# Statistics of the second pair on ScalarE, and three orders of a step, in a fused GroupNorm, Hadamard and 1x1-convolution kernel

## The chip, the cores and the metric

One Trainium2 chip, one core. The metric is the device time of one execution in microseconds, the median of several; lower is better. Engine names are those of the profile: PE is TensorE, PEld its weight loads, DVE VectorE, ACT ScalarE, POOL GpSimd, SP the engine that issues the DMAs.

## What is computed

The input x is (16, 192, 56, 56) float32. Cut to what matters:

```python
def gn(v):                # GroupNorm, 32 groups of 6 channels, over 56*56 positions
    v = v.reshape(16, 32, 6, 56, 56)
    return ((v - mean(v)) / sqrt(var(v) + 1e-5)).reshape(16, 192, 56, 56)

def hadamard(v):          # channels padded from 192 to 256, times H, cut to 192
    return (pad(v) @ H)[:192]

def mlp(v):               # per position, over the 192 channels
    h = gelu(layernorm(W1 v + b1) * g1 + beta1)
    h = gelu(layernorm(W2 h + b2) * g2 + beta2)
    return W3 h + b3

x1 = x + hadamard(gn(x))
out = x1 + mlp(gn(x1))
```

## The kernel before

Two images make a pair; channels 0 to 127 of the two images are blocks 0 and 1, channels 128 to 191 of both share the 128 partitions of block 2. A pair is cut into six units of 512 positions (48 units in all, the leftover 64 positions of each pair are gathered into one more, at place 44). A unit's float32 values are split into fp16 high and low parts: ScalarE makes the high part, VectorE the low one (for the GELU outputs GpSimd). A GroupNorm needs the statistics of a whole pair before its first unit can be scaled, so bn_stats of x run 14 units ahead of the first convolution, and the Hadamard product, the residual and the statistics of x1 seven units ahead. The prologue does all of that for pair 0; then 51 steps follow, and step g calls, on each engine in a fixed order, layer 1 of unit g, layer 2 of unit g-1, layer 3 of unit g-2 and the work ahead. Steps 0 to 3 have more of the work ahead than later ones, by FIRST_STATS, FIRST_H and FIRST_XS.

Of the kernel before, what the change touches and what calls it, by code (L numbers as in the profile page):

```python
# [6 lines left out]
F32, F16 = mybir.dt.float32, mybir.dt.float16  # L7
# [34 lines left out]
FIRST_XS = {0: (-1, 6), 1: (7, 8), 2: (-1, 9), 3: (10, 11)}  # L42
FIRST_STATS = {0: (36, 36), 1: (36, 46), 2: (46, 46), 3: (46, 54)}
NL = N + 1
# [57 lines left out]
def build(nc, x, weights, biases, params, consts, out):  # L102
    ctx = ExitStack()
    with ctx:
        def sb(name, shape, dt):
            return ctx.enter_context(nc.sbuf_tensor(name, shape, dt))
# [41 lines left out]
        bn = [sb(f"bn{n}", [128, 2, 3, U + 1, BND], F32) for n in (1, 2)]  # L148
        gst = [sb(f"gst{n}", [128, 2, 4], F32) for n in (1, 2)]
        gsq_ch = sb("gsq_ch", [128, 4], F32)  # L150
        gsq = sb("gsq", [128, 4], F32)
# [42 lines left out]
        s_bn = [sem("bn_stats_x"), sem("bn_stats_x1")]  # L194
        s_gst = sem("gn_stats_ready")
        s_gred = sem("gn_reduced")
        s_gread = sem("gn_psum_read")
# [140 lines left out]
        def _(pe):  # L338
# [216 lines left out]
            def transposes(g, n, h):  # L555
# [16 lines left out]
                if h == 1:  # L572
                    last.then_inc(s_tp[n], 1)
                    held["tp1"] = s_ge[n], done + 2

            def step(g):
                group(g, 0, 0)
                transposes(g - 2, 1, 1)
                h_ab(h_unit(g, 0))
                group(g, 0, 1)  # L580
                h_c(h_unit(g, 0))
                h_left(h_unit(g, 0))
                gn_means(gn2_pair(g), 1)
                gn_means(gn1_pair(g), 0)
                group(g - 1, 1, 0)
                transposes(g, 0, 0)
                l3_ab(g - 2)
                group(g - 1, 1, 1)
                transposes(g, 0, 1)
                w1_shift(gn2_pair(g))  # L590
                h_shift(h_shift_pair(g))
                l3_c(g - 2)
                h_ab(h_unit(g, 1))
                h_c(h_unit(g, 1))
                transposes(g - 1, 1, 0)
                h_left(h_unit(g, 1))

# [13 lines left out]
            pe.wait_ge(s_ones, 1)  # L611
            run(step)


        @block.scalar
        def _(act):
# [63 lines left out]
            def gelu_hi(g, n, h):  # L680
# [8 lines left out]
                nc.scalar.activation(ge_hi[n][:, g % 2, PART[h], :], ge[n][:, PART[h], :], ACT.Copy).then_inc(s_ge_hi[n], 1)  # L689

            def step(g):
                squares(g, 0, 0, 0)
                squares(g, 0, 0, 1)
                gelu(g - 2, 1, 1)
                gelu_hi(g - 2, 1, 1)
                squares(g, 0, 1, 0)
                squares(g, 0, 1, 1)
                scaled_hi(xs_unit(g, 0), 0)
                split_left(g)
                scaled_hi(xs_unit(g, 0), 1)  # L700
                scaled_hi(xs_unit(g, 0), 2)
                squares(g - 1, 1, 0, 0)
                split_x1(unit_at(g + 1), 0)
                gelu(g, 0, 0)
                split_x1(unit_at(g + 1), 1)
                squares(g - 1, 1, 0, 1)
                gelu_hi(g, 0, 0)
                scaled_hi(xs_unit(g, 1), 0)
                split_x1(unit_at(g + 1), 2)
                squares(g - 1, 1, 1, 0)  # L710
                scaled_hi(xs_unit(g, 1), 1)
                squares(g - 1, 1, 1, 1)
                gelu(g, 0, 1)
                scaled_hi(xs_unit(g, 1), 2)
                gelu_hi(g, 0, 1)
                gelu(g - 1, 1, 0)
                gelu_hi(g - 1, 1, 0)
# [14 lines left out]
            def first_hi(c):  # L732
# [9 lines left out]
                nc.scalar.activation(xs_at(xs_hi, c, wide(c)), xs32[:, c % 2, :, 0:wide(c)], ACT.Copy).then_inc(s_xs_hi, 3)  # L742

            act.wait_ge(s_small, 32)
            act.wait_ge(s_cload, 32)
# [8 lines left out]
            nc.scalar.activation(w3st, w3st, ACT.Copy, scale=W_SCALE).then_inc(s_wcen, 1)  # L754
            weights_hi(2)
            for b in range(3):
                split_x1(0, b)
            run(step)


        @block.gpsimd
        def _(pool):
# [16 lines left out]
            def gelu_lo(g, n, h):  # L779
                if not 0 <= g < NL:  # L780
# [3 lines left out]
                                        ALU.subtract).then_inc(s_ge_lo[n], 1)  # L784

            def step(g):
                rstd(g, 0, 0)
                gelu_lo(g - 2, 1, 1)
                rstd(g, 0, 1)
                groupnorm_rstd(gn2_pair(g), 1)  # L790
                groupnorm_rstd(gn1_pair(g), 0)
                rstd(g - 1, 1, 0)
                gelu_lo(g, 0, 0)
                rstd(g - 1, 1, 1)
                gelu_lo(g, 0, 1)
                gelu_lo(g - 1, 1, 0)
# [17 lines left out]
            groupnorm_rstd(0, 1)  # L814
            run(step)


        @block.vector
        def _(dve):
# [47 lines left out]
            def stats_x(blocks):  # L867

                for a, b in (divmod(i, 3) for i in blocks):
                    if a >= N:  # L870
                        continue
                    if b == 0:
                        dve.wait_ge(s_load[a % U], 48 * (a // U + 1))
                    ins = nc.vector.bn_stats(bn[0][:, (a // U) % 2, b, a % U, :], xcols(a, b))  # L874
                    if a % U == U - 1:
                        ins = nc.vector.bn_stats(bn[0][:, (a // U) % 2, b, U, :], xleft(a, b))
                    if b == 2:
                        ins.then_inc(s_bn[0], 1)

            def stats_part(g, i):  # L880
                first, end = FIRST_STATS.get(g, (3 * (g + STATS_AHEAD), 3 * (g + STATS_AHEAD + 1)))
                stats_x(range(first + (end - first) * i // 3, first + (end - first) * (i + 1) // 3))

            def first_stats(g):
                if g == 0:
                    stats_x(range(25, 36))

# [55 lines left out]
            def gn_stats(q, n):  # L943
# [3 lines left out]
                dve.wait_ge(s_bn[n], U * (q + 1))  # L947
                for b in range(2):
                    nc.vector.bn_aggr(gst[n][:, :, b], bn[n][:, q % 2, b, :, :].rearrange("p u s -> p (u s)"))
                for i in range(2):  # L950
# [6 lines left out]
                do(nc.vector.tensor_tensor(gsq_ch[:, :], gst[n][:, 0, :], gst[n][:, 0, :], ALU.mult))  # L957
                nc.vector.tensor_tensor(gst[n][:, 1, :], gst[n][:, 1, :], gsq_ch[:, :], ALU.add).then_inc(s_gst, 1)

# [110 lines left out]
            def final_c(g):  # L1070
# [4 lines left out]
                nc.vector.scalar_tensor_tensor(out=block, in0=hl[:, 0, 0:UT], scalar=1.0 / W_SCALE, in1=block, op0=ALU.mult, op1=ALU.add).then_inc(s_fin, 1)  # L1075

            def step(g):
                stats_part(g, 0)
                first_stats(g)
                stats_part(g, 1)  # L1080
                stats_part(g, 2)
                gn_stats(gn2_pair(g), 1)
                gn_stats(gn1_pair(g), 0)
                residual(h_unit(g, 0), 0)
                normalise(g, 0, 0)
                residual(h_unit(g, 0), 1)
                stats_x1(h_unit(g, 0), 0)
                residual(h_unit(g, 0), 2)
                gn_var(gn2_pair(g), 1)
                stats_x1(h_unit(g, 0), 1)  # L1090
                split_left_lo(g)
                residual_left(h_unit(g, 0))
                scaled_lo(xs_unit(g, 0), 0)
                gn_var(gn1_pair(g), 0)
                scaled_lo(xs_unit(g, 0), 1)
                gn_shift(gn2_pair(g), 1)
                normalise(g, 0, 1)
                scaled_lo(xs_unit(g, 0), 2)
                x1_split_lo(unit_at(g + 1), 0)
                x1_split_lo(unit_at(g + 1), 1)  # L1100
                final_ab(g - 2)
                normalise(g - 1, 1, 0)
                gn_shift(gn1_pair(g), 0)
                x1_split_lo(unit_at(g + 1), 2)
                gn_w1_bias(gn2_pair(g))
                gn_h_bias(h_shift_pair(g))
                stats_x1(h_unit(g, 0), 2)
                final_c(g - 2)
                scaled_lo(xs_unit(g, 1), 0)
                scaled_lo(xs_unit(g, 1), 1)  # L1110
                normalise(g - 1, 1, 1)
                residual(h_unit(g, 1), 0)
                residual(h_unit(g, 1), 1)
                stats_x1(h_unit(g, 1), 0)
                stats_x1(h_unit(g, 1), 1)
                residual(h_unit(g, 1), 2)
                residual_left(h_unit(g, 1))
                scaled_lo(xs_unit(g, 1), 2)
                stats_x1(h_unit(g, 1), 2)

# [18 lines left out]
            gn_stats(0, 1)  # L1139
            stats_x(range(18, 21))  # L1140
            gn_var(0, 1)
            stats_x(range(21, 23))
            gn_shift(0, 1)
            stats_x(range(23, 25))
            gn_w1_bias(0)
            for b in range(3):
                x1_split_lo(0, b)
            run(step)


def run(step):
    for g in range(NL + 2):
        step(g)

# [77 lines left out]
```

## Time and profile before

| what | value |
| --- | --- |
| time, median of 3 | 953.49 us (949.47 to 953.74) |
| profiled execution, its own time | 953.4 us |
| its span | 951.6 us |
| TensorE clock granted, mean | 0.969 |
| busy: PE, DVE, ACT, POOL | 839.3, 799.7, 811.4, 579.4 us |

The span in 40 slices of 23.8 us, each digit the busy share in tenths, the clock in tenths of full speed:

```profile
PE   0637779899999999999999999999999999988975
DVE  7799799999999999999999999999897878554522
ACT  0735777789998998899989999899899998999972
PEclk9976798999999999999999999999999999999997
```

The prologue ends near 72 us, in the fourth slice. From about 200 to 780 us all three engines are at 90% or more of every slice nearly throughout; after that VectorE has less to do, as no work ahead is left. The two costliest bn_stats groups, of x (L874) and of x1 (L918), with their count, busy time, mean time of one and the idle time before them:

```profile
L918 DVE BATCH_NORM_STATS2 bn<-X 128x6 f32<-128x512 f32 x144 | 98.1, 684 | 0.2
L874 DVE BATCH_NORM_STATS2 bn<-X 128x6 f32<-128x512 f32 x144 | 90.5, 677 | 3.0 <-DMA X<-x 2.9
```

### The profile page before, as it was taken

To read this page: it belongs to the slowest core of one execution; us is meant where nothing else is said; L and a number is where in the kernel's file an instruction comes from. 1 tells how busy PE (TensorE), PEld (TensorE's weight loads), DVE (VectorE), ACT (ScalarE), POOL (GpSimd) and SP (SyncE) were. 2 spreads that over 40 slices of the span, in tenths; PEclk is the share of its full clock that TensorE was granted. 3 is DMA by queue.
4 is the path that set the end of the run, shared out by engine and by line. 5 is a ranking of instruction groups with operands and counts; after the bars stand their busy time and mean duration, and the time that the engine had idled before them with its cause. 6 is when DMAs were issued, how large, how long until landed. Compare 5 with 4: busy or idle time off the path is not lost.

```text
span 951.6 us, 22193 instructions
## 1 busy us (share of the span) xinstructions
PE 839.3 (88%) x8345; PEld 556.7 (58%) x8345; DVE 799.7 (84%) x1413; ACT 811.4 (85%) x2390; POOL 579.4 (61%) x420
## 2 busy tenths in 40 slices
PE   0637779899999999999999999999999999988975
PEld 0215546566666666666666666666666666666652
DVE  7799799999999999999999999999897878554522
ACT  0735777789998998899989999899899998999972
POOL 0543455457666676676766766667567675767671
PEclk9976798999999999999999999999999999999997
DMA  9643022223323333233332423323112131212122
GB/s 292 194 116 92 1 68 67 73 68 101 104 68 105 101 105 101 72 102 104 101 105 67 128 78 96 103 74 105 34 40 68 34 95 40 72 35 68 34 67 67
DMA packets 52090, 81.99 MB, mean 86 GB/s; under 512 B 14608, under 2 KB 14736, under 8 KB 51856
## 3 DMA queue, kind: packets, MB, share of 16 engines
q1 hardware_dynamic: 51984, 80.58, 28.0%
q8 instruction: 67, 1.10, 0.5%
q14 instruction: 39, 0.32, 0.1%
HBM read 41.23 MB, written 39.32 MB: 85 GB/s over the span
## 4 chain that ended last, share of the span: by engine, by line
DVE 39%; ACT 31%; PE 15%; POOL 7%; issue 5%; SPq 1%; DMA 1%; POOLq 0%; ACTq 0%
ACT z L659 10%; DVE z L1052 7%; ACT ge L671 7%; ACT ge_hi L689 5%; DVE X L901 5%; DVE xs_lo L892 5%; POOL ge_lo L783 5%; DVE bn L918 4%; DVE bn L874 4%; DVE x_lo L1034 4%; ACT x_hi L636 3%; ACT ge L676 3%; PE tm L551 3%; ACT xs_hi L625 2%; DVE X L1067 2%
## 5 line engine op out<-in xcount | busy, mean ns | idle before, releaser
L783 POOL TENSOR_TENSOR ge_lo<-ge,ge_hi 128x512 f16<-128x512 f32 x196 | 321.4, 1650 | 105.7 <-ACT ge_hi L689 105.7
L775 POOL TENSOR_TENSOR rs<-ssq,neg_half 128x4 f32<-128x4 f32 x196 | 224.5, 1145 | 190.4 <-ACT z L659 190.0
L659 ACT ACTIVATE z<-tm 128x194 f32<-128x194 f32 x784 | 250.5, 338 | 57.6 <-PE tm L551 55.8
L1052 DVE TENSOR_TENSOR z<-tm,rs 128x768 f32<-128x768 f32 x196 | 186.0, 949 | 46.5 <-POOL rs L775 44.6
L689 ACT ACTIVATE ge_hi<-ge 128x512 f16<-128x512 f32 x196 | 166.5, 849 | 4.5
L659 ACT ACTIVATION_READ_ACCUMULATOR z<-tm 128x1 f32 x784 | 167.5, 214 | 0.0
L671 ACT ACTIVATE ge<-tp,par 128x512 f32<-128x512 f32 x196 | 154.7, 789 | 11.7 <-PE tp L563 11.4
L901 DVE SCALAR_TENSOR_TENSOR X<-hl,h_bias,X 128x512 f32<-128x512 f32 x138 | 101.9, 741 | 42.3 <-PE hl L407 42.1
L563 PE MATMUL tp<-cst,z 128*128 128x128 f32 x784 | 122.6, 280 | 7.6 <-ACT ge L671 5.9
L636 ACT ACTIVATE x_hi<-X,gscale 128x512 f16<-128x512 f32 x144 | 105.2, 732 | 21.9 <-DVE gshift L990 21.9
L1034 DVE SCALAR_TENSOR_TENSOR x_lo<-X,gscale,x_hi 128x512 f16<-128x512 f32 x144 | 103.6, 744 | 5.1 <-ACT x_hi L636 5.0
L563 PEld LDWEIGHTS tp<-cst,z 128*128 128x128 f32 x784 | 86.8, 143 | 29.8 <-issue 24.2
L918 DVE BATCH_NORM_STATS2 bn<-X 128x6 f32<-128x512 f32 x144 | 98.1, 684 | 0.2
L551 PE MATMUL tm<-w_hi,ge_hi 128*128 128x192 f16 x392 | 98.3, 251 | 0.0
L551 PE MATMUL tm<-w_lo,ge_hi 128*128 128x192 f16 x392 | 97.2, 248 | 0.0
L551 PE MATMUL tm<-w_hi,ge_lo 128*128 128x192 f16 x392 | 97.1, 248 | 0.0
L551 PE MATMUL tm<-w_hi,x_hi 128*128 128x192 f16 x384 | 96.9, 252 | 0.0
L551 PE MATMUL tm<-w_lo,x_hi 128*128 128x192 f16 x384 | 95.9, 250 | 0.0
L551 PE MATMUL tm<-w_hi,x_lo 128*128 128x192 f16 x384 | 95.8, 250 | 0.0
L892 DVE SCALAR_TENSOR_TENSOR xs_lo<-X,gscale,xs_hi 128x512 f16<-128x512 f32 (+1 forms) x129 | 95.0, 761 | 0.1
L874 DVE BATCH_NORM_STATS2 bn<-X 128x6 f32<-128x512 f32 x144 | 90.5, 677 | 3.0 <-DMA X<-x 2.9
L625 ACT ACTIVATE xs_hi<-X,gscale 128x512 f16<-128x512 f32 (+1 forms) x129 | 86.1, 740 | 5.0 <-DVE gscale L981 4.7
(170 smaller groups left out, 1875.4 us busy)
## 6 DMA issues: line engine op xcount, KB each, us to landing
out<-X SPq DMA_DIRECT2D x48, 512.0 KB, 2.9
X<-x SPq DMA_DIRECT2D x40, 512.0 KB, 4.0
out<-X SPq DMA_DIRECT2D x98, 128.0 KB, 3.0
X<-x SPq DMA_DIRECT2D x80, 128.0 KB, 4.0
X<-x SPq DMA_DIRECT2D x8, 576.0 KB, 4.6
X<-x SPq DMA_DIRECT2D x16, 144.0 KB, 4.7
X<-weights SPq DMA_DIRECT2D x1, 1024.0 KB, 10.6
out<-X SPq DMA_DIRECT2D x8, 64.0 KB, 2.9
```

Of the source, the lines that this page charges most:

```text
L551: last = nc.tensor.matmul(dst[:, i, k * TW:k * TW + C], tokens(act, slice(0, 128), i, k), w[:, 3 * i, :], start=False, stop=(r == 2), skip ...
L563: last = nc.tensor.transpose(tp[:, 0, i * HALF + k * TT:i * HALF + (k + 1) * TT], z[n][:, 2 * h + k, at:at + 128], ident[0:TT, 0:TT])
L659: last = nc.scalar.activation(z[n][:, 2 * h + k, i * TW:(i + 1) * TW], tm[h][:, i, k * TW:(k + 1) * TW], ACT.Square, scale=float(C) ** -0. ...
L671: nc.scalar.activation(ge[n][:, 2 * h:2 * h + 2, :], tp[:, 0, 0:2 * HALF].rearrange("p (b t) -> p b t", b=2), ACT.Gelu, bias=par[:, 4 * n ...
L689: nc.scalar.activation(ge_hi[n][:, g % 2, PART[h], :], ge[n][:, PART[h], :], ACT.Copy).then_inc(s_ge_hi[n], 1)
L775: nc.gpsimd.tensor_tensor(rs[n][:, 2 * h:2 * h + 2, :], ssq[n][:, 2 * h:2 * h + 2, :], neg_half[0:TT, 0:4].rearrange("p (i k) -> p i k", i=2),
L783: nc.gpsimd.tensor_tensor(ge_lo[n][:, g % 2, PART[h], :], ge[n][:, PART[h], :], ge_hi[n][:, g % 2, PART[h], :], ALU.subtract).then_inc(s_g ...
L892: ins = nc.vector.scalar_tensor_tensor(out=xs_at(xs_lo, a, wide(a))[:, b, :], in0=xcols(a, b, wide(a)), scalar=scale1(a // U, b), in1=xs_a ...
L901: nc.vector.scalar_tensor_tensor(out=xcols(a, b), in0=tp[:, 0, 0:UT] if b == 2 and a < U else hl[:, b % 2, 0:UT], scalar=h_bias[:, (a // U ...
L918: ins = nc.vector.bn_stats(bn[1][:, (a // U) % 2, b, a % U, :], xcols(a, b))
L1034: ins = nc.vector.scalar_tensor_tensor(out=x1_lo[:, a % 2, b, :], in0=xcols(a, b), scalar=scale2(a // U, b), in1=x1_hi[:, a % 2, b, :], op ...
L1052: nc.vector.tensor_tensor(z[n][:, 2 * h:2 * h + 2, 0:2 * C].rearrange("p k (i o) -> p i k o", i=2), tm[h][:, :, 0:2 * TW].rearrange("p i ( ...
```

## The change

For pair 1, the statistics of blocks 0 and 1 of x no longer come from bn_stats on VectorE. ScalarE passes over each block in two halves of 1568 elements, once with Copy and once with Square, and accumulates the mean and the mean square (`moments`); three of the four pairs of passes stand before split_x1 of unit 0, the fourth behind it. Block 2 stays with bn_stats, and gn_stats of pair 1 adds ScalarE's two halves. The statistics of pair 2 are spread over steps 0 to 3 as 7, 4, 3 and 4 blocks (before: 0, 10, 0 and 8; step 0 also had 11 of pair 1), in six pieces a step. Steps 0 to 5 run the order `first`, steps 6 to 41 `step`, steps 42 to 50 `last`. `last` is left out below: it is the step without the calls that have no argument there; against the old order ScalarE's split_x1 comes before and between the squares of layer 2, its split_left behind them, and VectorE's final_c and split_left_lo come later.

```diff
--- before.py
+++ after.py
@@ -40,7 +40,7 @@
 STATS_AHEAD = 2 * U + 2
 FIRST_H = {1: (6, -1), 2: (7, 8), 3: (9, -1), 4: (10, 11)}
 FIRST_XS = {0: (-1, 6), 1: (7, 8), 2: (-1, 9), 3: (10, 11)}
-FIRST_STATS = {0: (36, 36), 1: (36, 46), 2: (46, 46), 3: (46, 54)}
+FIRST_STATS = {0: (36, 43), 1: (43, 47), 2: (47, 50), 3: (50, 54)}
 NL = N + 1
 DPOS = 44
 LEFT_SPLIT = {DPOS - 3: (0, 1, 2), DPOS - 2: (3, 4, 5), DPOS - 1: (6, 7)}
@@ -147,6 +147,7 @@
         rs = [sb(f"rs{n}", [TT, K, 2], F32) for n in (1, 2)]
         bn = [sb(f"bn{n}", [128, 2, 3, U + 1, BND], F32) for n in (1, 2)]
         gst = [sb(f"gst{n}", [128, 2, 4], F32) for n in (1, 2)]
+        acc = sb("acc", [128, 2, 2, 2], F32)
         gsq_ch = sb("gsq_ch", [128, 4], F32)
         gsq = sb("gsq", [128, 4], F32)
         gmu = sb("gmu", [128, 2, 4], F32)
@@ -193,6 +194,7 @@
         s_left_hi, s_left_lo = sem("leftovers_hi_ready"), sem("leftovers_lo_ready")
         s_bn = [sem("bn_stats_x"), sem("bn_stats_x1")]
         s_gst = sem("gn_stats_ready")
+        s_acc = sem("pair1_moments_ready")
         s_gred = sem("gn_reduced")
         s_gread = sem("gn_psum_read")
         s_gvar = sem("gn_var_ready")
@@ -573,6 +575,28 @@
                     last.then_inc(s_tp[n], 1)
                     held["tp1"] = s_ge[n], done + 2
 
+            def first(g):
+                group(g, 0, 0)
+                h_ab(h_unit(g, 0))
+                transposes(g - 2, 1, 1)
+                group(g, 0, 1)
+                h_c(h_unit(g, 0))
+                h_left(h_unit(g, 0))
+                gn_means(gn2_pair(g), 1)
+                gn_means(gn1_pair(g), 0)
+                group(g - 1, 1, 0)
+                transposes(g, 0, 0)
+                l3_ab(g - 2)
+                group(g - 1, 1, 1)
+                transposes(g, 0, 1)
+                w1_shift(gn2_pair(g))
+                h_shift(h_shift_pair(g))
+                l3_c(g - 2)
+                h_ab(h_unit(g, 1))
+                transposes(g - 1, 1, 0)
+                h_c(h_unit(g, 1))
+                h_left(h_unit(g, 1))
+
             def step(g):
                 group(g, 0, 0)
                 transposes(g - 2, 1, 1)
@@ -590,10 +614,19 @@
                 w1_shift(gn2_pair(g))
                 h_shift(h_shift_pair(g))
                 l3_c(g - 2)
-                h_ab(h_unit(g, 1))
-                h_c(h_unit(g, 1))
                 transposes(g - 1, 1, 0)
-                h_left(h_unit(g, 1))
+
+            def last(g):
...
 
             pe.wait_ge(s_cload, 32)
             pe.wait_ge(s_fill, 1)
@@ -609,7 +642,7 @@
             w1_shift(0)
             pe.wait_ge(s_wlo, 3)
             pe.wait_ge(s_ones, 1)
-            run(step)
+            run(first, step, last)
 
 
         @block.scalar
@@ -688,30 +721,77 @@
                         act.wait_ge(s_l3, 2 * (g - 1))
                 nc.scalar.activation(ge_hi[n][:, g % 2, PART[h], :], ge[n][:, PART[h], :], ACT.Copy).then_inc(s_ge_hi[n], 1)
 
+            def first(g):
+                split_left(g)
+                squares(g, 0, 0, 0)
+                squares(g, 0, 0, 1)
+                gelu(g - 2, 1, 1)
+                squares(g, 0, 1, 0)
+                squares(g, 0, 1, 1)
+                gelu_hi(g - 2, 1, 1)
+                scaled_hi(xs_unit(g, 0), 0)
+                scaled_hi(xs_unit(g, 0), 1)
+                scaled_hi(xs_unit(g, 0), 2)
+                squares(g - 1, 1, 0, 0)
+                split_x1(unit_at(g + 1), 0)
+                split_x1(unit_at(g + 1), 1)
+                gelu(g, 0, 0)
+                squares(g - 1, 1, 0, 1)
+                split_x1(unit_at(g + 1), 2)
+                gelu_hi(g, 0, 0)
+                scaled_hi(xs_unit(g, 1), 0)
+                scaled_hi(xs_unit(g, 1), 1)
+                gelu(g, 0, 1)
+                squares(g - 1, 1, 1, 0)
+                squares(g - 1, 1, 1, 1)
+                scaled_hi(xs_unit(g, 1), 2)
+                gelu(g - 1, 1, 0)
+                gelu_hi(g, 0, 1)
+                gelu_hi(g - 1, 1, 0)
+
             def step(g):
+                squares(g, 0, 0, 0)
+                squares(g, 0, 0, 1)
+                gelu(g - 2, 1, 1)
+                gelu_hi(g - 2, 1, 1)
+                scaled_hi(xs_unit(g, 0), 0)
+                squares(g, 0, 1, 0)
+                squares(g, 0, 1, 1)
+                scaled_hi(xs_unit(g, 0), 1)
+                split_left(g)
+                scaled_hi(xs_unit(g, 0), 2)
+                squares(g - 1, 1, 0, 0)
+                split_x1(unit_at(g + 1), 0)
+                squares(g - 1, 1, 0, 1)
+                split_x1(unit_at(g + 1), 1)
+                gelu(g, 0, 0)
+                split_x1(unit_at(g + 1), 2)
+                gelu_hi(g, 0, 0)
+                squares(g - 1, 1, 1, 0)
+                squares(g - 1, 1, 1, 1)
+                gelu(g, 0, 1)
+                gelu_hi(g, 0, 1)
+                gelu(g - 1, 1, 0)
+                gelu_hi(g - 1, 1, 0)
+
+            def last(g):
...
@@ -740,6 +820,23 @@
                     act.wait_ge(s_h, 2 * (c - 1))
                 act.wait_ge(s_xs32, c)
                 nc.scalar.activation(xs_at(xs_hi, c, wide(c)), xs32[:, c % 2, :, 0:wide(c)], ACT.Copy).then_inc(s_xs_hi, 3)
+
+            def moments(b, part):
+
+
+                unused = ge_hi + ge_lo
+                if b == 0 and part == 0:
+                    for u in range(U):
+                        act.wait_ge(s_load[u], 96)
+                for k in range(2):
+                    at = SLOT + b * BLK + k * (HW // 2)
+                    done = 4 * b + 2 * part + k
+                    if done >= 4:
+                        act.wait_ge(s_acc, done - 3)
+                    nc.scalar.activation(unused[done % 4][:, :, :, :].rearrange("p a b t -> p (a b t)")[:, 0:HW // 2],
+                                         X[:, at:at + HW // 2], (ACT.Copy, ACT.Square)[part],
+                                         scale=float(HW) ** (-1, -0.5)[part],
+                                         accum_out=acc[:, part, b, k:k + 1]).then_inc(s_acc, 1)
 
             act.wait_ge(s_small, 32)
             act.wait_ge(s_cload, 32)
@@ -753,9 +850,13 @@
                 weights_hi(n)
             nc.scalar.activation(w3st, w3st, ACT.Copy, scale=W_SCALE).then_inc(s_wcen, 1)
             weights_hi(2)
+            moments(0, 0)
+            moments(0, 1)
+            moments(1, 0)
             for b in range(3):
                 split_x1(0, b)
-            run(step)
+            moments(1, 1)
+            run(first, step, last)
 
 
         @block.gpsimd
@@ -783,12 +884,34 @@
                 nc.gpsimd.tensor_tensor(ge_lo[n][:, g % 2, PART[h], :], ge[n][:, PART[h], :], ge_hi[n][:, g % 2, PART[h], :],
                                         ALU.subtract).then_inc(s_ge_lo[n], 1)
 
+            def first(g):
+                rstd(g, 0, 0)
+                rstd(g, 0, 1)
+                groupnorm_rstd(gn2_pair(g), 1)
+                gelu_lo(g - 2, 1, 1)
+                groupnorm_rstd(gn1_pair(g), 0)
+                rstd(g - 1, 1, 0)
+                gelu_lo(g, 0, 0)
+                rstd(g - 1, 1, 1)
+                gelu_lo(g, 0, 1)
+                gelu_lo(g - 1, 1, 0)
+
             def step(g):
                 rstd(g, 0, 0)
                 gelu_lo(g - 2, 1, 1)
+                groupnorm_rstd(gn2_pair(g), 1)
                 rstd(g, 0, 1)
-                groupnorm_rstd(gn2_pair(g), 1)
+                rstd(g - 1, 1, 0)
+                gelu_lo(g, 0, 0)
                 groupnorm_rstd(gn1_pair(g), 0)
+                rstd(g - 1, 1, 1)
+                gelu_lo(g, 0, 1)
+                gelu_lo(g - 1, 1, 0)
+
+            def last(g):
...
@@ -812,7 +935,7 @@
             pool.wait_ge(s_whi, 3)
             nc.gpsimd.tensor_tensor(w3_lo[:, :, :], w3st, w3_hi[:, :, :], ALU.subtract).then_inc(s_wlo, 1)
             groupnorm_rstd(0, 1)
-            run(step)
+            run(first, step, last)
 
 
         @block.vector
@@ -867,9 +990,9 @@
             def stats_x(blocks):
 
                 for a, b in (divmod(i, 3) for i in blocks):
-                    if a >= N:
+                    if a >= N or a // U == 1 and b < 2:
                         continue
-                    if b == 0:
+                    if b == 0 or a // U == 1:
                         dve.wait_ge(s_load[a % U], 48 * (a // U + 1))
                     ins = nc.vector.bn_stats(bn[0][:, (a // U) % 2, b, a % U, :], xcols(a, b))
                     if a % U == U - 1:
@@ -877,13 +1000,9 @@
                     if b == 2:
                         ins.then_inc(s_bn[0], 1)
 
-            def stats_part(g, i):
+            def stats_part(g, i, parts=3):
                 first, end = FIRST_STATS.get(g, (3 * (g + STATS_AHEAD), 3 * (g + STATS_AHEAD + 1)))
-                stats_x(range(first + (end - first) * i // 3, first + (end - first) * (i + 1) // 3))
-
-            def first_stats(g):
-                if g == 0:
-                    stats_x(range(25, 36))
+                stats_x(range(first + (end - first) * i // parts, first + (end - first) * (i + 1) // parts))
 
             def scaled_lo(a, b):
                 if not 0 <= a < N:
@@ -945,8 +1064,10 @@
                     return
                 do = chain(q, n, 0)
                 dve.wait_ge(s_bn[n], U * (q + 1))
-                for b in range(2):
-                    nc.vector.bn_aggr(gst[n][:, :, b], bn[n][:, q % 2, b, :, :].rearrange("p u s -> p (u s)"))
+                moments = q == 1 and n == 0
+                if not moments:
+                    for b in range(2):
+                        nc.vector.bn_aggr(gst[n][:, :, b], bn[n][:, q % 2, b, :, :].rearrange("p u s -> p (u s)"))
                 for i in range(2):
                     last = nc.vector.bn_aggr(gst[n][lower[i], :, 2 + i],
                                              bn[n][lower[i], q % 2, 2, :, :].rearrange("p u s -> p (u s)"))
@@ -955,7 +1076,13 @@
 
                     do(nc.vector.tensor_tensor(gst[n][:, 0, :], gst[n][:, 0, :], b3, ALU.subtract))
                 do(nc.vector.tensor_tensor(gsq_ch[:, :], gst[n][:, 0, :], gst[n][:, 0, :], ALU.mult))
-                nc.vector.tensor_tensor(gst[n][:, 1, :], gst[n][:, 1, :], gsq_ch[:, :], ALU.add).then_inc(s_gst, 1)
+                squares = nc.vector.tensor_tensor(gst[n][:, 1, :], gst[n][:, 1, :], gsq_ch[:, :], ALU.add)
+                if moments:
+                    link(squares)
+                    dve.wait_ge(s_acc, 8)
+                    nc.vector.tensor_tensor(gst[0][:, :, 0:2], acc[:, :, :, 0], acc[:, :, :, 1], ALU.add).then_inc(s_gst, 1)
+                else:
+                    squares.then_inc(s_gst, 1)
 
             def gn_var(q, n):
                 if q is None:
@@ -1074,49 +1201,96 @@
                 block = left[:, 2, :] if g == DPOS else xcols(unit_at(g), 2)
                 nc.vector.scalar_tensor_tensor(out=block, in0=hl[:, 0, 0:UT], scalar=1.0 / W_SCALE, in1=block, op0=ALU.mult, op1=ALU.add).then_inc(s_fin, 1)
 
+            def first(g):
+                stats_part(g, 0, 6)
+                stats_part(g, 1, 6)
+                stats_part(g, 2, 6)
+                stats_part(g, 3, 6)
+                gn_stats(gn2_pair(g), 1)
+                stats_part(g, 4, 6)
+                stats_part(g, 5, 6)
+                gn_stats(gn1_pair(g), 0)
+                residual(h_unit(g, 0), 0)
+                residual_left(h_unit(g, 0))
+                residual(h_unit(g, 0), 1)
+                normalise(g, 0, 0)
+                split_left_lo(g)
+                gn_var(gn2_pair(g), 1)
+                stats_x1(h_unit(g, 0), 0)
+                stats_x1(h_unit(g, 0), 1)
+                residual(h_unit(g, 0), 2)
+                normalise(g, 0, 1)
+                gn_shift(gn2_pair(g), 1)
+                scaled_lo(xs_unit(g, 0), 0)
+                scaled_lo(xs_unit(g, 0), 1)
+                gn_var(gn1_pair(g), 0)
+                x1_split_lo(unit_at(g + 1), 0)
+                x1_split_lo(unit_at(g + 1), 1)
+                scaled_lo(xs_unit(g, 0), 2)
+                final_ab(g - 2)
+                stats_x1(h_unit(g, 0), 2)
+                normalise(g - 1, 1, 0)
+                gn_w1_bias(gn2_pair(g))
+                x1_split_lo(unit_at(g + 1), 2)
+                gn_shift(gn1_pair(g), 0)
+                scaled_lo(xs_unit(g, 1), 0)
+                gn_h_bias(h_shift_pair(g))
+                final_c(g - 2)
+                scaled_lo(xs_unit(g, 1), 1)
+                scaled_lo(xs_unit(g, 1), 2)
+                residual(h_unit(g, 1), 0)
+                residual(h_unit(g, 1), 1)
+                normalise(g - 1, 1, 1)
+                residual(h_unit(g, 1), 2)
+                stats_x1(h_unit(g, 1), 0)
+                stats_x1(h_unit(g, 1), 1)
+                residual_left(h_unit(g, 1))
+                stats_x1(h_unit(g, 1), 2)
+
             def step(g):
                 stats_part(g, 0)
-                first_stats(g)
                 stats_part(g, 1)
                 stats_part(g, 2)
                 gn_stats(gn2_pair(g), 1)
                 gn_stats(gn1_pair(g), 0)
                 residual(h_unit(g, 0), 0)
+                residual(h_unit(g, 0), 1)
                 normalise(g, 0, 0)
-                residual(h_unit(g, 0), 1)
                 stats_x1(h_unit(g, 0), 0)
                 residual(h_unit(g, 0), 2)
                 gn_var(gn2_pair(g), 1)
                 stats_x1(h_unit(g, 0), 1)
+                gn_var(gn1_pair(g), 0)
                 split_left_lo(g)
+                scaled_lo(xs_unit(g, 0), 0)
                 residual_left(h_unit(g, 0))
-                scaled_lo(xs_unit(g, 0), 0)
-                gn_var(gn1_pair(g), 0)
                 scaled_lo(xs_unit(g, 0), 1)
                 gn_shift(gn2_pair(g), 1)
+                scaled_lo(xs_unit(g, 0), 2)
                 normalise(g, 0, 1)
-                scaled_lo(xs_unit(g, 0), 2)
                 x1_split_lo(unit_at(g + 1), 0)
                 x1_split_lo(unit_at(g + 1), 1)
                 final_ab(g - 2)
                 normalise(g - 1, 1, 0)
+                stats_x1(h_unit(g, 0), 2)
+                gn_h_bias(h_shift_pair(g))
+                x1_split_lo(unit_at(g + 1), 2)
                 gn_shift(gn1_pair(g), 0)
+                gn_w1_bias(gn2_pair(g))
+                normalise(g - 1, 1, 1)
+                final_c(g - 2)
+
+            def last(g):
...
 
             fills()
             layer_biases()
@@ -1137,20 +1311,21 @@
             for b in range(3):
                 stats_x1(U - 1, b)
             gn_stats(0, 1)
-            stats_x(range(18, 21))
+            stats_x(range(18, 24))
             gn_var(0, 1)
-            stats_x(range(21, 23))
+            stats_x(range(24, 30))
             gn_shift(0, 1)
-            stats_x(range(23, 25))
+            stats_x(range(30, 36))
             gn_w1_bias(0)
             for b in range(3):
                 x1_split_lo(0, b)
-            run(step)
-
-
-def run(step):
+            run(first, step, last)
+
+
+def run(first, step, last):
+
     for g in range(NL + 2):
-        step(g)
+        (first if g < U else last if g >= N - U else step)(g)
 
 
 def blocks5(m):
```

## Rows read from the trace of the kernel before

**Rows 1.** Chain of waits, 60 to 200 us: start us, us, what.

```profile
72.13 5.35 DVE bn L874 x9
...
80.62 1.72 PE hl L357 x8
...
90.38 5.95 DVE bn L874 x10
...
134.91 3.56 DVE bn L874 x6
```

**Rows 2.** Timeline of ScalarE, 44 to 84 us: start us, us, instruction [idle before].

```profile
43.64 1.48 ACT L742 ACTIVATE xs_hi<-X 128x1536 f16<-128x1536 f32 x1 [0.73 <-PE tp L424]
...
67.26 1.95 ACT L636 ACTIVATE x_hi<-X,gscale 128x512 f16<-128x512 f32 x3 [12.53 <-DVE gshift L990]
```

**Rows 3.** Stretches: PE, PEld, DVE, ACT, POOL busy us, granted clock, DMA share, GB/s.

```profile
100.00:120.00 20.00, 16.21 (x144) 12.28 (x145) 13.32 (x20) 16.39 (x48) 10.50 (x8) 0.80 0.00 1
...
400.00:500.00 100.00, 97.62 (x1004) 65.98 (x1003) 95.40 (x168) 95.07 (x286) 69.15 (x50) 1.00 0.32 98
```

More of the change, by code:

```diff
@@ L592, in step @@
                 l3_c(g - 2)
-                h_ab(h_unit(g, 1))
-                h_c(h_unit(g, 1))
                 transposes(g - 1, 1, 0)
-                h_left(h_unit(g, 1))
+            def last(g):
+                group(g, 0, 0)
+                transposes(g - 2, 1, 1)
+                group(g, 0, 1)
+                group(g - 1, 1, 0)
+                transposes(g, 0, 0)
+                l3_ab(g - 2)
+                group(g - 1, 1, 1)
+                transposes(g, 0, 1)
+                l3_c(g - 2)
+                transposes(g - 1, 1, 0)
             pe.wait_ge(s_cload, 32)
@@ L697, in step @@
                 squares(g, 0, 1, 1)
-                scaled_hi(xs_unit(g, 0), 0)
+                split_x1(unit_at(g + 1), 0)
+                split_x1(unit_at(g + 1), 1)
+                squares(g - 1, 1, 0, 0)
+                split_x1(unit_at(g + 1), 2)
                 split_left(g)
[L700 to L703, printed above, removed]
                 gelu(g, 0, 0)
-                split_x1(unit_at(g + 1), 1)
                 squares(g - 1, 1, 0, 1)
                 gelu_hi(g, 0, 0)
-                scaled_hi(xs_unit(g, 1), 0)
-                split_x1(unit_at(g + 1), 2)
                 squares(g - 1, 1, 1, 0)
-                scaled_hi(xs_unit(g, 1), 1)
                 squares(g - 1, 1, 1, 1)
                 gelu(g, 0, 1)
-                scaled_hi(xs_unit(g, 1), 2)
                 gelu_hi(g, 0, 1)
@@ L788, in step @@
                 gelu_lo(g - 2, 1, 1)
+                groupnorm_rstd(gn2_pair(g), 1)
                 rstd(g, 0, 1)
-                groupnorm_rstd(gn2_pair(g), 1)
+                rstd(g - 1, 1, 0)
+                gelu_lo(g, 0, 0)
                 groupnorm_rstd(gn1_pair(g), 0)
+                rstd(g - 1, 1, 1)
+                gelu_lo(g, 0, 1)
+                gelu_lo(g - 1, 1, 0)
+            def last(g):
+                rstd(g, 0, 0)
+                gelu_lo(g - 2, 1, 1)
+                rstd(g, 0, 1)
                 rstd(g - 1, 1, 0)
@@ L1102, in step @@
                 normalise(g - 1, 1, 0)
+                stats_x1(h_unit(g, 0), 2)
+                gn_h_bias(h_shift_pair(g))
+                x1_split_lo(unit_at(g + 1), 2)
                 gn_shift(gn1_pair(g), 0)
+                gn_w1_bias(gn2_pair(g))
+                normalise(g - 1, 1, 1)
+                final_c(g - 2)
+            def last(g):
+                normalise(g, 0, 0)
+                normalise(g, 0, 1)
+                x1_split_lo(unit_at(g + 1), 0)
+                x1_split_lo(unit_at(g + 1), 1)
+                split_left_lo(g)
+                final_ab(g - 2)
+                normalise(g - 1, 1, 0)
                 x1_split_lo(unit_at(g + 1), 2)
-                gn_w1_bias(gn2_pair(g))
-                gn_h_bias(h_shift_pair(g))
-                stats_x1(h_unit(g, 0), 2)
+                normalise(g - 1, 1, 1)
                 final_c(g - 2)
[L1109 to L1119, printed above, removed]
             fills()
```

## The prediction

> The change acts first where the second pair's statistics hold up the start. There VectorE is the engine that ends last: between 72 and 78 us the chain of waits runs through nine bn_stats, between 90 and 96 us through ten, at 135 us through six more [rows 1]. Fourteen bn_stats leave VectorE (twelve blocks of units 6 to 11 and two leftovers), about 0.6 us each, 8.4 us. ScalarE gets eight passes over 1568 elements instead; a copy of 1536 took 1.48 us, so with the reads of the accumulators they take about 13 us, and six of the eight fit into the 12.5 us in which ScalarE waits before 67.26 us [rows 2]. The last two end near 72.5 us, before its next work, so they cost nothing.
>
> On the path: in step 0 the group means' matmuls, which start at 80.62 us [rows 1], can start about 1.6 us earlier and are then held by TensorE's first groups. Step 1 has four blocks where ten stood (-3.6 us), step 2 gets three that it had not (+1.8 us), step 3 has four in place of eight (-2.4 us). That is 5.8 us. The order of the first steps may give 2 us more, as VectorE is busy only 13.32 of 20 us between 100 and 120 us [rows 3].
>
> In the regular steps no work is removed, only reordered; TensorE, VectorE and ScalarE are busy 97.6, 95.4 and 95.1 us of 100 there [rows 3]. I put 1.5 us on that, over some 36 steps. The last steps hang on a loop through all engines whose order stays, so 0. Sum: 5.8 + 2 + 1.5 = 9.3 us, 953.5 - 9.3 = 944.2 us.
>
> The strongest way to the other side: with all three engines nearly full, the later normalise and GELU of the regular step cost 0.4 us in each of 36 steps, 14.4 us, against 5.8 us won, and the time is 962 us.
>
> I predict 944 us, 8 times in 10 between 934 and 956 us; faster by over 0.5% 0.66, within 0.5% 0.19, slower 0.15.

## The result, and the profile after

| what | before | after |
| --- | --- | --- |
| time, median (runs of both on the same chip, four each) | 952.2 us (949.47 to 953.74) | 937.94 us (936.34 to 938.82) |
| profiled execution's own time, span | 953.4, 951.6 us | 938.82, 937.0 us |
| TensorE clock granted, mean | 0.969 | 0.983 |
| busy: PE, DVE, ACT, POOL | 839.3, 799.7, 811.4, 579.4 us | 827.6, 788.2, 820.8, 559.9 us |

After over before is 0.9847, 95% interval 0.9823 to 0.9871: 14.3 us less. The forecast was 944 us.

The slices of the span after, as before: busy tenths, and the granted clock.

```profile
PE   0546889899999999999999999999999999888975
DVE  6798899899999999999999999999988878554522
ACT  0787879699998999899989999899989989999972
PEclk9986999999999999999999999999999999999998
```

The groups of bn_stats after; L997 is the line that was L874. Twelve of its instructions are gone, and two of the small ones for leftovers (0.21 us each, 24 before and 22 after).

```profile
L1037 DVE BATCH_NORM_STATS2 bn<-X 128x6 f32<-128x512 f32 x144 | 97.5, 683 | 0.0
...
L997 DVE BATCH_NORM_STATS2 bn<-X 128x6 f32<-128x512 f32 x132 | 83.5, 679 | 5.3 <-DMA X<-x 5.2
```

Two stretches after, in the columns of [rows 3]. Between 100 and 120 us VectorE is busy 3.5 us longer than before, and the granted clock is 1.00 where it was 0.80.

```profile
100.00:120.00 20.00, 15.66 (x163) 10.62 (x161) 16.79 (x24) 18.40 (x56) 12.24 (x10) 1.00 0.01 2
...
400.00:500.00 100.00, 98.01 (x1004) 65.79 (x1004) 96.25 (x171) 95.20 (x287) 65.11 (x50) 1.00 0.31 96
```

VectorE's timeline after, 72 to 95 us (start us, us, instruction, idle before and what ended it). The eleven blocks in a row of step 0 are seven, the ten of step 1 [rows 1] are four; the pieces of a step stand back to back, so each step still has one lump, only smaller. The four blocks end so early that VectorE waits 0.96 us for the Hadamard product.

```profile
74.09 4.25 DVE L997 BATCH_NORM_STATS2 bn<-X 128x6 f32<-128x512 f32 x7
...
79.82 0.96 DVE L1179 TENSOR_TENSOR z<-tm,rs 128x768 f32<-128x768 f32 x1 [0.30 <-POOL rs L876]
82.39 0.96 DVE L1179 TENSOR_TENSOR z<-tm,rs 128x768 f32<-128x768 f32 x1 [1.60 <-POOL rs L876]
...
90.19 2.47 DVE L997 BATCH_NORM_STATS2 bn<-X 128x6 f32<-128x512 f32 x4
93.62 1.41 DVE L1020 SCALAR_TENSOR_TENSOR X<-hl,h_bias,X 128x512 f32<-128x512 f32 x2 [0.96 <-PE hl L409]
```

ScalarE's timeline after, 54 to 82 us (the reads of the accumulators left out). The passes over 1568 elements take 1.49 us each; the last ends at 74.14 us, and ScalarE then still waits 2.77 us for TensorE.

```profile
62.63 1.49 ACT L836 ACTIVATE ge_hi<-X 128x1568 f16<-128x1568 f32 x1
64.12 1.49 ACT L836 ACTIVATE ge_hi<-X 128x1568 f16<-128x1568 f32 x1
69.31 1.95 ACT L669 ACTIVATE x_hi<-X,gscale 128x512 f16<-128x512 f32 x3 [3.60 <-DVE gshift L1117]
71.16 1.49 ACT L836 ACTIVATE ge_lo<-X 128x1568 f16<-128x1568 f32 x1
72.65 1.49 ACT L836 ACTIVATE ge_lo<-X 128x1568 f16<-128x1568 f32 x1
77.00 0.33 ACT L692 ACTIVATE z<-tm 128x194 f32<-128x194 f32 x1 [2.77 <-PE tm L553]
```

**A yardstick for all runs.** final_ab runs once in every step from 2 on, so its starts mark the steps. The prologue's end moves by itself: VectorE's x_lo of unit 0 starts at 70.06 us before and at 72.11 us after, and between 69.55 and 73.97 us in all traces of this case, as the first loads land sooner or later (the last of VectorE's first bn_stats, which wait for them, starts at 20.03 us before and at 22.06 us after). So the table counts the first steps from there: (start of final_ab in step 7) less (start of x_lo of unit 0), against the kernel before. The next columns are what steps 7 to 41 and 41 to 50 take against before. Each row is one profiled execution; the time is the median of the timed runs. The regular steps repeat closely: the five kernels that have VectorE's new regular order unchanged win 4.0 to 4.2 us there. The first steps are less sure: that of the statistics alone was the slowest of its four executions, with a granted clock of 0.974 where the other three had 0.979.

| kernel | to step 7 | steps 7 to 41 | steps 41 to 50 | time, ratio to before |
| --- | --- | --- | --- | --- |
| after | -11.3 | -4.0 | 0.0 | 937.94 us, 0.9847 |
| the orders alone | -1.0 | -4.2 | -0.2 | 948.32 us, 0.9955 |
| the statistics alone | -8.3 | -0.1 | 0.0 | 945.49 us, 0.9924 |
| after, ScalarE's regular order old | -11.1 | -4.0 | -0.1 | 937.91 us, 0.985 |
| after, VectorE's regular order old | -10.7 | +1.2 | +1.0 | 945.21 us, 0.9924 |
| after, pair 2's statistics in the old places | -3.9 | -4.1 | -0.6 | 947.17 us, 0.993 |
| after, final_c ahead of the last normalise | -11.4 | -1.6 | 0.0 | 941.67 us, 0.9874 |
| the orders and the new places, no passes on ScalarE | -5.4 | -4.1 | -0.3 | 946.83 us, 0.994 |

For the kernel after the parts sum to its span: 2.05 (later loads) - 11.3 - 4.0 - 1.3 (the very end, told below) = -14.6 us.

### The profile page after: what moved, and what is told of

Its sections match the earlier page's. It is cut to its first block, busy times and chain, and to the rows that moved or that the text cites. A ratio compares the mean times of both kernels' runs of the same rounds, so it can differ in the third digit from the quotient of the medians.

```text
span 937.0 us, 22198 instructions
## 1 busy us (share of the span) xinstructions
PE 827.6 (88%) x8345; PEld 549.7 (59%) x8345; DVE 788.2 (84%) x1398; ACT 820.8 (88%) x2406; POOL 559.9 (60%) x420
## 4 chain that ended last, share of the span: by engine, by line
PE 46%; DVE 33%; ACT 10%; POOL 6%; issue 2%; DMA 1%; SPq 1%; POOLq 0%; ACTq 0%
PE tm L553 12%; DVE z L1179 7%; PE tm L548 6%; DVE X L1020 6%; PE tp L565 5%; DVE xs_lo L1011 4%; DVE bn L1037 4%; POOL ge_lo L884 4%; PE hl L467 4%; ACT z L692 3%; PE hl L404 3%; PE tm L542 3%; DVE bn L997 2%; DVE x_lo L1161 2%; PE tp L572 2%; PE hl L490 2%
## 5 line engine op out<-in xcount | busy, mean ns | idle before, releaser
L876 POOL TENSOR_TENSOR rs<-ssq,neg_half 128x4 f32<-128x4 f32 x196 | 205.8, 1050 | 148.5 <-ACT z L692 146.6
L1020 DVE SCALAR_TENSOR_TENSOR X<-hl,h_bias,X 128x512 f32<-128x512 f32 x138 | 98.7, 741 | 38.1 <-PE hl L409 37.8
L565 PE MATMUL tp<-cst,z 128*128 128x128 f32 x784 | 120.6, 276 | 8.0 <-ACT ge L704 6.9
L1037 DVE BATCH_NORM_STATS2 bn<-X 128x6 f32<-128x512 f32 x144 | 97.5, 683 | 0.0
L553 PE MATMUL tm<-w_lo,x_hi 128*128 128x192 f16 x384 | 95.4, 249 | 0.0
L553 PE MATMUL tm<-w_hi,x_lo 128*128 128x192 f16 x384 | 95.4, 249 | 0.0
L1011 DVE SCALAR_TENSOR_TENSOR xs_lo<-X,gscale,xs_hi 128x512 f16<-128x512 f32 (+1 forms) x129 | 91.8, 754 | 1.7 <-ACT xs_hi L658 1.4
L658 ACT ACTIVATE xs_hi<-X,gscale 128x512 f16<-128x512 f32 (+1 forms) x129 | 88.8, 732 | 5.0 <-DVE gscale L1108 5.0
L997 DVE BATCH_NORM_STATS2 bn<-X 128x6 f32<-128x512 f32 x132 | 83.5, 679 | 5.3 <-DMA X<-x 5.2
```

The lines of the kernel that those rows point to most:

```text
L553: last = nc.tensor.matmul(dst[:, i, k * TW:k * TW + C], tokens(act, slice(0, 128), i, k), w[:, 3 * i, :], start=False, stop=(r == 2), skip ...
L565: last = nc.tensor.transpose(tp[:, 0, i * HALF + k * TT:i * HALF + (k + 1) * TT], z[n][:, 2 * h + k, at:at + 128], ident[0:TT, 0:TT])
L876: nc.gpsimd.tensor_tensor(rs[n][:, 2 * h:2 * h + 2, :], ssq[n][:, 2 * h:2 * h + 2, :], neg_half[0:TT, 0:4].rearrange("p (i k) -> p i k", i=2),
L1011: ins = nc.vector.scalar_tensor_tensor(out=xs_at(xs_lo, a, wide(a))[:, b, :], in0=xcols(a, b, wide(a)), scalar=scale1(a // U, b), in1=xs_a ...
L1020: nc.vector.scalar_tensor_tensor(out=xcols(a, b), in0=tp[:, 0, 0:UT] if b == 2 and a < U else hl[:, b % 2, 0:UT], scalar=h_bias[:, (a // U ...
L1037: ins = nc.vector.bn_stats(bn[1][:, (a // U) % 2, b, a % U, :], xcols(a, b))
```

## Experiments

**The orders alone** (`orders_only`), to tell what the first steps win by order from what they win by the statistics.

```diff
-FIRST_STATS = {0: (36, 43), 1: (43, 47), 2: (47, 50), 3: (50, 54)}
+FIRST_STATS = {0: (36, 36), 1: (36, 46), 2: (46, 46), 3: (46, 54)}
...
-            moments(0, 0)
...
-                moments = q == 1 and n == 0
+                moments = False
...
-                    if a >= N or a // U == 1 and b < 2:
+                    if a >= N:
...
+                if g == 0:
+                    stats_x(range(25, 36))
```

Cut: all four calls of moments go, the last addition stands at the head of VectorE's `first`, and the prologue's ranges of stats_x are the old ones again.

> The three orders are kept, the statistics of pair 1 go back to VectorE (bn_stats in the prologue and in step 0, and the old distribution over steps 0 to 3). Theory A: the early gain (about 9 to 10 us by step 7 in the trace) is mostly VectorE's fourteen bn_stats and their placement, worth 6 to 8 us; then this kernel keeps 1 to 3 us of the early gain and the 4 us of the regular steps, and takes 945 to 947 us. Theory B: the early gain is mostly the order of the first steps, which lets VectorE and ScalarE fill their waits; then this kernel takes 938 to 942 us. Either way the regular steps should take as long as in the kernel after (about 0.8 us less in a round of six steps than before).

Measured: 948.32 us (946.62 to 950.83), ratio 0.9955 (0.994 to 0.997). The first steps keep 1.0 us, the regular steps all of theirs. Theory A stands, B falls; the time lies 1.3 us above what A gave.

**The statistics alone** (`stats_only`): on every engine `first`, `step` and `last` hold the old order. One place of many, in TensorE's `first`:

```diff
             def first(g):
                 group(g, 0, 0)
+                transposes(g - 2, 1, 1)
                 h_ab(h_unit(g, 0))
-                transposes(g - 2, 1, 1)
...
```

> ScalarE's passes for pair 1 and the new distribution of the statistics are kept, all 51 steps run the order of before on every engine. Theory A (statistics): 944 to 946 us, 6 to 8 us under before, all of it won by step 7. Theory B (order of the first steps): 948 to 951 us. If the two parts add, its gain and that of the orders alone sum to about 14.5 us; if the order of the first steps was made for the statistics in their new place, the sum is well under that.

Measured: 945.49 us (944.43 to 947.36), ratio 0.9924 (0.99 to 0.9948), 8.3 us won in the first steps. Theory A again. With the orders' 1.0 us that makes 9.3 us of 11.3 in the traces. By the medians the two kernels won 6.7 and 3.9 us, 10.6 of 14.3. Both ways 2 to 4 us seem to come only with both parts, but each ratio is uncertain by 1.5 to 2.5 us, so that is not certain.

**ScalarE's and VectorE's regular orders** (`act_step_old`, `dve_step_old`), each set back by itself in the kernel after.

```diff
             def step(g):   # ScalarE: the body of before
...
-                scaled_hi(xs_unit(g, 0), 0)
                 squares(g, 0, 1, 0)
                 squares(g, 0, 1, 1)
+                scaled_hi(xs_unit(g, 0), 0)
...
             def step(g):   # VectorE, in the other kernel: the body of before
...
                 gn_shift(gn1_pair(g), 0)
                 x1_split_lo(unit_at(g + 1), 2)
...
                 final_c(g - 2)
...
                 normalise(g - 1, 1, 1)
...
```

> The kernel after, with ScalarE's regular order (steps 6 to 41) as before. If the 4 us that the regular steps win (0.8 us in a round of six) come from ScalarE's order (scaled_hi ahead of the second squares, in time in which ScalarE waited for TensorE), they are lost: 942 us. If they come from VectorE's order, the time stays at 938 us.

> The kernel after, with VectorE's regular order (steps 6 to 41) as before. If the 4 us of the regular steps come from VectorE's order (both residuals in a row, final_c behind the last normalise), they are lost: 942 us. If they come from ScalarE's order, the time stays at 938 us. Both this and the run with ScalarE's old order at 942 us would say that the two orders are of use only together.

Measured: with ScalarE's old order 937.91 us (937.34 to 940.04), the same as after. With VectorE's old order 945.21 us (944.6 to 947.66), 7.3 us more; in the trace, steps 7 to 41 take 5.2 us more, of which 4.0 was the win, and steps 41 to 50 1.0 us more. So the win needs VectorE's new order and not ScalarE's, and VectorE's old order beside the new ones of the other engines even costs 1.2 us in the regular steps. GpSimd has a new regular order too; whether it has a part in either was not tried.

**Pair 2's statistics in the old places** (`old_lumps`).

```diff
-FIRST_STATS = {0: (36, 43), 1: (43, 47), 2: (47, 50), 3: (50, 54)}
+FIRST_STATS = {0: (36, 36), 1: (36, 46), 2: (46, 46), 3: (46, 54)}
```

> The kernel after, with only the table of where pair 2's statistics go set back: 0, 10, 0 and 8 blocks in steps 0 to 3 in place of 7, 4, 3 and 4 (ScalarE's passes and all orders kept). The same 18 bn_stats run on VectorE. If what counts is how many bn_stats VectorE has to run in the first steps, the time stays at 938 us (within 1 us). If the small pieces are what wins, because ten in a row stand ahead of the residual and normalise that the other engines wait for, 2 to 4 us are lost: 940 to 942 us, all of it by step 7.

Measured: 947.17 us (945.77 to 947.62), ratio 0.993 (0.9907 to 0.9953). The same count of bn_stats in other steps loses 7.4 us of the 11.3 (3.9 are left), where 2 to 4 us were expected. Its chain of waits, 72 to 142 us (start us, us, what), runs through the lumps, as before the change:

```profile
91.14 0.75 DVE xs_lo L1011
91.90 5.94 DVE bn L997 x10
97.85 1.41 DVE X L1020 x2
...
133.74 3.56 DVE bn L997 x6
```

Of the 7.4 us, 5.1 lie between the final_ab of step 2 and that of step 4, around the lump of eight in step 3. Behind that lump TensorE's next matmul waits for a residual for 5.02 us, and in the kernel after for 1.82 us (TensorE's timelines, this kernel first):

```profile
141.93 0.61 PE L421 MATMUL hl<-xs_hi,h 128*128 128x512 f16 x1 [5.02 <-DVE X L1020]
...
134.51 0.39 PE L421 MATMUL hl<-xs_hi,h 128*128 128x512 f16 x1 [1.82 <-DVE X L1020]
```

Counted from the final_ab of step 2, this matmul starts 3.2 us later than in the kernel after (19.2 against 16.0 us). From it to the final_ab of step 4 the same 242 matmuls take 28.2 us at a granted clock of 0.88, against 26.4 us at 1.00: 1.9 us more, although no order and no bn_stats differ there.

**Final_c ahead of the last normalise** (`final_c_first`), VectorE's regular order.

```diff
-                normalise(g - 1, 1, 1)
                 final_c(g - 2)
+                normalise(g - 1, 1, 1)
```

> The kernel after, with two calls of VectorE's regular order swapped back: final_c ahead of the last normalise of layer 2. Theory N: in the kernel before TensorE waits for that normalise with its next transposes and the Hadamard product behind them, so its place is what the regular steps win; then 3 to 4 us of the 4.0 are lost (0.6 us or more in a round of six steps) and the time is 941 to 942 us. Rival R: the win lies in the other moves (both residuals in a row, gn_shift behind x_lo, h_bias ahead of it); then the time stays within 1 us of 938 and a round of six steps stays at 101.5 us.

Measured: 941.67 us (938.73 to 943.51), ratio 0.9874 (0.9847 to 0.9901). The interval overlaps that of the kernel after, so the time alone doesn't settle it. The trace does: in steps 7 to 41 1.6 us of the 4.0 are left (the five kernels with VectorE's new regular order unchanged show 4.0 to 4.2), and the step that ran 17.26 us before and 16.64 us after runs 17.14 us. Theory N holds for 2.5 of 4.0 us, less than the 3 to 4 that it gave; the other 1.6 us belong to the other moves, and which of them was not tried.

**The new places without ScalarE's passes** (`spread_no_passes`): the kernel of the orders alone, with the new table.

```diff
-FIRST_STATS = {0: (36, 36), 1: (36, 46), 2: (46, 46), 3: (46, 54)}
+FIRST_STATS = {0: (36, 43), 1: (43, 47), 2: (47, 50), 3: (50, 54)}
```

> The kernel of the orders alone (statistics of pair 1 on VectorE, eleven of their blocks in step 0), with the new table of where pair 2's statistics go: 7, 4, 3 and 4 blocks in steps 0 to 3. VectorE then runs 18 bn_stats in step 0, 4 in step 1. Theory S (the spreading alone is worth it, ScalarE's passes only 2 to 3 us): it adds its 7 us to the 1 us of the orders, and the time is 940 to 943 us. Theory P (the spreading is of use only because the passes on ScalarE have emptied step 0 and the wait ahead of it): seven more blocks in step 0 lie on the path, 4 us lost there for 3.6 us won in step 1 and 2.4 in step 3, and the time is 946 to 949 us.

Measured: 946.83 us, from 942.72 to 950.44 over ten runs, ratio 0.994 (0.9914 to 0.9965); the profiled execution took 944.03 us. The ten runs fall into two groups: five of 942.72 to 945.15 us, with mean granted clocks of 0.977 to 0.979, and five of 948.5 to 950.44 us, all at 0.969. The median lies between them, where no run is, so its agreement with theory P decides nothing. The trace is of the faster group: there the spreading by itself adds 4.4 us (5.4 against 1.0), more than the 2.0 us that P reckoned and less than the 7 us of S. In the other half of the runs it adds next to nothing (948.32 us without it), and no trace here shows those. What P named is there: in step 0 VectorE runs eleven blocks of pair 1 and then seven more, ahead of normalise (VectorE's timeline of this kernel, 73 to 90 us):

```profile
73.68 5.43 DVE L993 BATCH_NORM_STATS2 bn<-X 128x6 f32<-128x512 f32 x9
...
80.59 4.24 DVE L993 BATCH_NORM_STATS2 bn<-X 128x6 f32<-128x512 f32 x7
...
86.15 1.81 DVE L1175 TENSOR_TENSOR z<-tm,rs 128x768 f32<-128x768 f32 x2
```

Against this trace the kernel after wins 5.5 of its 5.9 us ahead of the final_ab of step 2, where the passes have taken the eleven blocks away. With the new orders in all four, the first steps win 1.0 us with neither part, 3.9 us with the passes, 5.4 us with the new places (in the faster half of its runs) and 11.3 us with both.

## Why the forecast of 944 us held, and what it mis-sized

The change made the kernel faster by 14.3 us (952.2 to 937.94 us, ratio 0.9847); 944 us had been forecast, with 934 to 956 us as the range. The direction and the place were right. The win was put at 9.3 us, 5 us too small, and the forecast started from 953.5 us where all four runs of the kernel before give 952.2. Both parts of the win, the first steps and the regular ones, came out larger than forecast.

**The main cause is where and on which engine bn_stats run in the first six steps.** With the order of every step as before, and only ScalarE's passes and the new places of pair 2's statistics, the kernel took 945.5 us (ratio 0.9924), and its trace won 8.3 us up to step 7 (counted, here and below, in one profiled execution each, from the end of the prologue, where VectorE starts x_lo of unit 0, to the start of final_ab in step 7; final_ab is VectorE's first addition of layer 3's result, once in every step from 2 on). With the orders alone it took 948.3 us and won 1.0 us there. Neither half of the statistics does it by itself: with the passes on ScalarE but pair 2's blocks put back as lumps of ten and eight the kernel took 947.2 us and the first steps won 3.9 us; with the new places but all statistics on VectorE it took 946.8 us and won 5.4 us; with both, 11.3 us. (The 5.4 us are of one of five runs at 942.7 to 945.2 us; five others took 948.5 to 950.4 us.) The passes empty step 0 on VectorE, and the spreading uses the room: with all statistics on VectorE and the new places, 18 bn_stats stand in step 0, and 5.5 us of the 5.9 lost there come before the final_ab of step 2.

Step by step:

- *Fourteen bn_stats leave VectorE, eight passes on ScalarE cost nothing.* Right. The bn_stats of x run 132 times instead of 144. The two others that go are small ones of 0.21 us, so VectorE is rid of 7.4 us and not of the 8.4 us that were reckoned; the sum did not use that figure. The passes took 8 x 1.49 = 11.9 us; about 13 us had been forecast, with the reads of the accumulators on top, but these (0.19 us each) run beside the passes, which start 1.50 us apart. ScalarE still waited 2.77 us for TensorE after the last.
- *The group means start 1.6 us earlier.* A little small. They start 10.6 us behind x_lo of unit 0 in the kernel before (80.62 - 70.06) and 8.1 us behind it after (80.19 - 72.11), 2.5 us less, and then stand right behind TensorE's matmuls of layer 1, as had been said.
- *Six blocks fewer in step 1, three more in step 2, four fewer in step 3, 5.8 us with the step above.* This term failed in size. It counts what VectorE runs, at 0.6 us a block. The statistics alone won 8.3 us, and the places alone, with the count unchanged, moved the first steps by 7.4 us (947.2 us against 937.9 us), where this counting gives 3.6 - 1.8 + 2.4 = 4.2 us for steps 1 to 3. What it leaves out is what the wait does to TensorE's clock. Before, the lump that starts at 134.9 us in step 3 stands ahead of a residual, and TensorE's next matmul waits for that residual (TensorE's timeline before):

```profile
142.28 0.61 PE L419 MATMUL hl<-xs_hi,h 128*128 128x512 f16 x1 [3.45 <-DVE X L901]
```

  The stretches around it, before (start:end, us, PE busy with its matmuls, granted clock, DMA share, GB/s):

```profile
136.00:142.00 6.00, 2.84 (x33) 1.00 0.02 6
142.00:148.00 6.00, 5.72 (x32) 0.52 0.00 0
```

  After, the same stretches run 118 matmuls instead of 65, at 1.00 throughout:

```profile
136.00:142.00 6.00, 4.94 (x48) 1.00 0.00 0
142.00:148.00 6.00, 6.00 (x70) 1.00 0.01 3
```

  From x_lo of unit 0 to the final_ab of step 7 the granted clock was 0.89 before and 0.95 after; with pair 2's statistics in lumps it was 0.92. A level of 0.5 is 1.2 of 2.4 GHz: twelve matmuls of layer 1 take 0.96 us there and 0.49 us at full clock. The Trainium skill, "TensorE: Matmul & The Clock Gate", Part 1, says that the throttled state is the default and that activity releases it; by that rule an idle wait costs more than its own length, and the trace agrees (2.84 us busy in 6 us, then 0.52). How much is clock and how much waiting can be read for step 3, which the counting puts at 2.4 us and where 5.1 of the 7.4 us lie. With the lump of eight TensorE's matmul behind the wait starts 3.2 us later than in the kernel after, counted from the final_ab of step 2; from there to the final_ab of step 4, with the same work in the same order, it loses 1.9 us more, at a granted clock of 0.88 against 1.00. The rest lies ahead of the final_ab of step 2 and was not separated. Smaller lumps do not rule the low clock out: with the statistics alone changed, a wait of 2.65 us in step 3 was followed by a stretch (136 to 140 us) at 0.52.
- *The order of the first steps may give 2 us.* 1.0 us by itself, and 3.0 us beside the new statistics (11.3 - 8.3), the latter from two single executions.
- *1.5 us from the regular steps.* Mis-sized: 4.0 us. All three engines looked full (97.6, 95.4 and 95.1 us of 100), but the chain of waits before shows one late instruction. Chain before, 450 to 484 us (start us, us, what; pieces of under 0.05 us left out):

```profile
471.62 0.59 DVE X L1075
472.21 0.88 DVE z L1052
473.13 0.66 PE tp L563 x4
473.79 0.22 PE tp L570 x2
474.01 0.86 PE hl L402 x4
474.87 0.56 PE hl L407 x4
475.45 0.75 DVE X L901
```

  final_c (L1075) runs ahead of the last normalise of layer 2 (L1052), TensorE's transposes (tp) wait for that normalise, the Hadamard product (hl) stands behind them in TensorE's order, and VectorE itself then waits for that product. After, the normalise comes first, and TensorE goes through without a wait (chain after, the same step, likewise):

```profile
460.23 0.50 PE tm L548 x12
460.72 1.09 PE tm L553 x12
461.82 0.44 PE tp L565 x4
462.26 0.22 PE tp L572 x2
462.47 0.86 PE hl L404 x4
463.34 0.56 PE hl L409 x4
463.92 1.41 DVE X L1020 x2
```

  This step went from 17.26 to 16.64 us. With just these two calls swapped back it took 17.14 us, and steps 7 to 41 kept 1.6 of the 4.0 us (941.7 us in all); which moves win those 1.6 us stays open. ScalarE's new regular order had no part in it: without it the kernel took 937.9 us. The Trainium skill, "Perfetto Trace Analysis", section Identifying the Most-Contended Engine, calls matmul busy time a poor measure of how close TensorE is to its limit, since matmuls are pipelined; here it read 97.62 us of 100 before and 98.01 after, while a round of six steps fell from 102.4 to 101.6 us.
- *Nothing from the last steps.* Right: steps 41 to 50 took the same to 0.1 us, 15.16 us a step in the loop before and after. The span of after is 1.3 us shorter at its very end by the clock alone: the last layer-3 matmuls ran at 0.50 before and at 1.00 after. That is one execution each, not part of what the change does for certain.
- *The way to the other side: a later normalise and GELU cost 0.4 us in each regular step.* It didn't happen with the orders as they are. It can: with VectorE's old regular order beside the new ones of the other engines, steps 7 to 41 took 1.2 us more than in the kernel before, and the kernel 945.2 us.

## What to carry to other kernels

Work that may run at any time should be spread over many steps, so that no long lump stands ahead of an instruction that another engine needs; here 7, 4, 3 and 4 blocks stood at the heads of four steps, in place of 10 and 8 at two, and the places of 18 bn_stats were worth 7.4 us with their number unchanged. Moving work to an engine that waits and spreading the rest belong together: in the first steps the passes alone won 2.9 us over the orders, the new places alone 4.4 us (in one of the faster half of its runs), both 10.3 us. Where all engines look full, follow the chain of waits across one step and ask whether an instruction nobody waits for stands ahead of one that somebody does.

## What the runs showed of the hardware

- TensorE's granted clock fell to its lower level after stretches with waits of a few microseconds, and the matmuls behind them took twice as long: 2.84 us busy in 6 us, then 6 us at 0.52, in the kernel before. Not every such wait did it: in the kernel after one of 2.80 us, up to 104.36 us, left it at 1.00, while with the statistics alone changed one of 2.65 us, up to 136.40 us, was followed by 0.52.
- What a lump costs can be split at the wait it causes: in step 3 3.2 us of longer wait, then 1.9 us for the same 242 matmuls at a granted clock of 0.88 instead of 1.00.
- The end of the prologue moved from 69.55 to 73.97 us between kernels whose instructions up to there differ little or not at all: between the kernel after and the one with two regular calls swapped, which are the same up to step 6, by 2.6 us (72.11 and 69.55). A difference of spans under 4 us between two single executions says nothing here unless it is counted from a mark behind the loads.
- ScalarE's pass over 1568 float32 elements with an accumulated sum took 1.49 us, as long as its copy of 1536 elements without one (1.48 us), and the passes followed each other every 1.50 us, the reads of the accumulators included. VectorE's bn_stats of 512 elements took 0.61 us each in a row (seven in 4.25 us).
